# Value products of the second cross attention: four chunks in every fourth step instead of two in every second

## The chip, the cores and the metric

The program runs on one core of one Trainium2 chip. The metric is the device time of one execution in microseconds (us), lower is better. The kernel before takes 1412.52 us, the median of three runs (1412.51 to 1415.54).

## The reference, cut to what matters

The reference is a two-layer decoder block over 16 sequences of 56 tokens with 128 features. Each layer is self attention, cross attention over a context of 16 x 1500 tokens, and a mixture of experts. The change is in the second layer's cross attention: 16 heads of 8 features each, with a softmax over 1500 context tokens.

```python
def _L1_xattn_ref(q, k, v, W_q, b_q, W_k, b_k, W_v, b_v, W_o, b_o):
    qh = _split_heads(q @ W_q.T + b_q, bs)
    kh = _split_heads(k @ W_k.T + b_k, bs)
    vh = _split_heads(v @ W_v.T + b_v, bs)
    scores = jnp.einsum('bhqd,bhkd->bhqk', qh, kh) / jnp.sqrt(jnp.float32(D_K))
    weight = jax.nn.softmax(scores, axis=-1)
    attn = jnp.einsum('bhqk,bhkd->bhqd', weight, vh)
    concat = attn.transpose(0, 2, 1, 3).reshape(bs, -1, D_MODEL)
    return concat @ W_o.T + b_o
```

## The kernel before, in words

Nothing is scheduled by a planner: each engine has its own hand-written loop, and the loops meet at semaphores. The second cross attention is in late_tensor (TensorE, PE), late_scalar (ScalarE, ACT), late_vector (VectorE, DVE), late_gpsimd (POOL) and late_sync (SP, which issues transfers). All run the same count g = 0 to 195. With 12 chunks of 125 context tokens per sequence, g gives a pass b = g // 12 and a step c = g % 12; the text below calls them pass b and step c. The steps are pipelined over sequences. In pass b, PE does in each step:

- the score maxima of sequence b + 1 (L1085, two matmuls of 500 columns, into three PSUM banks in turn; a bank is free again when DVE's L1410 has reduced it);
- the scores of the chunk n = g - 4, four steps behind (LAG), in two halves (L1105, four matmuls, two PSUM banks; each half waits for ACT's exponential L1329 of the same half one chunk earlier);
- in steps 2, 3 and 4 one piece each of the key projection of sequence b + 2 (L1044), in steps 6, 8 and 10 one piece each of its value projection (L1050). All six use PSUM bank 7, one after the other. A key piece goes to ACT (L1295, high part), then to DVE (L1404, low part), and only then may PE write the next piece (waits on khi and klo in project);
- in step 0 a small transposition (L1093);
- the value products of finished chunks (product, L1119): four matmuls of 32 columns by 224, each into its own 32 rows of a PSUM bank, over the exponentials of one chunk. The trace records each of these matmuls twice, so one chunk is 8 records and two chunks are 16;
- in step 7 the sums of the previous sequence (sums, L1127, of the same shape), after which DVE normalises (L1456, L1457).

The exponentials lie in LATE_P = 5 buffers. POOL adds them up (L1234), and for chunk 1 of a sequence DVE does (L1433). A buffer is used again when its product and its addition are done. ACT also prepares queries in step 5 (L1313, four instructions) and sends maxima by two transfers in steps 0 and 1 (L1349). After the third key piece of step 4, SP issues the twelve transfers of stack (L1277), which set up the keys that the maxima of step 0 of the next pass wait for.

Of the kernel before, what the change touches and what calls it, by code (L numbers as in the profile page):

```python
# [71 lines left out]
def decoder_kernel(nc, t, out):  # L72
# [4 lines left out]
    with ctx:  # L77
# [959 lines left out]
        def late_tensor(pe):  # L1037
            m = la

            def keys(b, piece, bank):  # L1040

                if piece == 0:
                    pe.wait_ge(ld_late[b % 2], 16 * (b // 2 + 1))
                nc.tensor.matmul(PS[:, bank, 0:KB], xa_w[:, 1, :], late_ctx[b % 2][:, piece * KB:(piece + 1) * KB],  # L1044
                                 start=True, stop=True).then_inc(m["kmm"], 1)

            def values(b, piece, bank):
                for j in range(4):
                    c = 4 * piece + j
                    mm = nc.tensor.matmul(PS[0:KC, bank, j * 128:(j + 1) * 128],  # L1050
                                          late_ctx[b % 2][:, c * KC:(c + 1) * KC], xa_w[:, 2, :],
                                          start=True, stop=True)
                mm.then_inc(m["vmm"], 1)

            def project(b, piece):

                if piece == 0:
                    if b >= 2:
                        pe.wait_ge(m["nmlow"], b - 1)
                elif piece < 4:  # L1060
                    pe.wait_ge(m["khi"], 3 * b + piece)
                    pe.wait_ge(m["klo"], 3 * b + piece)
                else:
                    pe.wait_ge(m["vev"], 3 * b + piece - 3)
                if piece < 3:
                    keys(b, piece, 7)
                else:
                    values(b, piece - 3, 7)

            def maxima(b, u):  # L1070

                s, w = u // NKB, u % NKB
                if u == 0:
                    pe.wait_ge(m["stack"], 16 * 12 * (b + 1))
                    if b:
                        pe.wait_ge(m["qset"], b)
                if b == 0:
                    if u < NKB:
                        pe.wait_ge(m["qlo"], u + 1)
                    if u % (2 * NKB) == 0:  # L1080
                        pe.wait_ge(m["q0set"], u // (2 * NKB) + 1)
                if b or s:
                    pe.wait_ge(m["mx"], NKB * (8 * b + s - 1) + w + 1)
                at = (s // 2) * S2 + w * KB
                nc.tensor.matmul(PS[0:2 * S, w, 0:KB], late_q[b % 3][0:3 * QUAD, s * 2 * S:(s + 1) * 2 * S],  # L1085
                                 late_k[b % 3][0:3 * QUAD, at:at + KB], start=True, stop=True)\
                    .then_inc(m["mxmm"], 1)

            def turn_maxima(b):

                pe.wait_ge(m["nmsplit"], b + 1)
                pe.wait_ge(m["vev"], 3 * min(b + 2, B))
                nc.tensor.transpose(PS[0:8, 7, 0:2 * S], late_nm[b % 2],  # L1093
                                    ident[0:2 * S, 0:2 * S]).then_inc(m["nmtr"], 1)

            def scores(b, c, half):
                at = 2 * (NC * b + c) + half
                if c == 0 and half == 0:
                    pe.wait_ge(m["nmrow"], 2 * 16 * (b + 1))
                if at >= 2:  # L1100
                    pe.wait_ge(m["exp"], at - 1)
                for a in range(2):
                    j = 2 * half + a
                    first = min(j * 4 * S, HQ - SCOLS)
                    mm = nc.tensor.matmul(PS[0:KC, 3 + half, a * SCOLS:(a + 1) * SCOLS],  # L1105
                                          late_k[b % 3][:, j * S2 + c * KC:j * S2 + (c + 1) * KC],
                                          late_q[b % 3][:, first:first + SCOLS], start=True, stop=True)
                mm.then_inc(m["sc"], 1)

            def product(b, c):  # L1110
                n = NC * b + c
                if c == 0:
                    if b >= 2:
                        pe.wait_ge(m["norm"], b - 1)
                    pe.wait_ge(m["vev"], 3 * b + 3)
                pe.wait_ge(m["exp"], 2 * n + 2)
                for j in range(4):
                    r = slice(32 * j, 32 * j + 32)
                    mm = nc.tensor.matmul(PS[r, 5 + b % 2, 0:4 * S], late_v[b % 3][0:KC, c, r],  # L1119
                                          late_p[n % LATE_P][:, j * 4 * S:(j + 1) * 4 * S],  # L1120
                                          start=c == 0, stop=c == NC - 1)
                mm.then_inc(m["pv"], 1)
# [8 lines left out]
            def out_bias(first, last):  # L1131
                n = (last - first) * S
                nc.tensor.matmul(out_columns(first, last), xa_w[:, 3, :], xa_bv[:, 0:1].broadcast_to([128, n]),
                                 start=True, stop=False)
# [22 lines left out]
            def rest():  # L1157
                def project_queries(j, a, bank):
                    nc.tensor.matmul(PS[0:3 * QUAD, bank, 0:HALF],
                                     late_wq[:, j, :, :].rearrange("p r c -> p (r c)"),  # L1160
                                     XN[:, a * HALF:(a + 1) * HALF], start=True, stop=True).then_inc(m["qp"], 1)

                pe.wait_ge(xn_ready, 2 * 4 + 2)
                pe.wait_ge(m["wqrep"], 1)
                for j in range(4):
                    project_queries(j, 0, j)
                for c in range(NC):
                    maxima(0, 2 * c)
                    maxima(0, 2 * c + 1)
                    if c < 3:  # L1170
                        if c == 0:
                            pe.wait_ge(ld_late[1], 16)
                        pe.wait_ge(m["vev"], c + 1)
                        keys(1, c, 4 + c)
                    elif c < 7:
                        if c == 4:
                            pe.wait_ge(m["qlo"], 4)
                        if c > 4:
                            pe.wait_ge(m["klo"], 3 + c - 4)
                        project_queries(c - 3, 1, Q_BANKS[c - 3])  # L1180
                    elif c < 10:
                        if c == 7:
                            pe.wait_ge(m["klo"], 6)
                        else:
                            pe.wait_ge(m["qlo"], c - 3)
                        values(1, c - 7, V_BANKS[c - 7])
                pe.wait_ge(m["qlo"], 8)
                for g in range(NC * B + LAG):
                    b, c = g // NC, g % NC
                    n = g - LAG  # L1190
                    if b + 1 < B:
                        maxima(b + 1, 2 * c)
                        maxima(b + 1, 2 * c + 1)
                    if 0 <= n:
                        scores(n // NC, n % NC, 0)
                        scores(n // NC, n % NC, 1)
                    if b + 2 < B and c in (2, 3, 4):
                        project(b + 2, c - 2)
                    if b + 2 < B and c in (6, 8, 10):
                        project(b + 2, c // 2)  # L1200
                    if c == 0 and 0 <= b < B:
                        turn_maxima(b)
                    if n % 2:
                        for before in (n - 2, n - 1):
                            if before >= 0:
                                product(before // NC, before % NC)
                    if n >= NC and n % NC == SUM_STEP[n >= NC * (B - 1)]:
                        sums(n // NC - 1)
                    if b == B - 1 and c == 5:
                        pe.wait_ge(m["wo"], 1)  # L1210
                        out_bias(0, HB)
                        out_heads(0, HB, range(4))
                product(B - 1, NC - 1)
                out_bias(HB, B - 1)
                out_heads(HB, B - 1, range(1))
                sums(B - 1)
                out_heads(HB, B - 1, range(1, 4))
                out_bias(B - 1, B)
                out_heads(B - 1, B, range(4))
# [1009 lines left out]
```

## Time and profile before

| what | value |
|---|---|
| median of three runs | 1412.52 us |
| the profiled execution | 1414.38 us, its span 1412.6 us |
| one pass of the second cross attention (steps 0 to 11) | 1024.97 to 1050.37, 25.40 us |
| stretch of passes 1 to 13 | 921.09 to 1253.74 us of the span |
| PE busy over the whole span | 1337.2 us (95%) |
| DVE, ACT, POOL busy over the whole span | 74%, 61%, 52% |

The span is the time from the first to the last instruction, and the rest of the execution lies around it. An engine's busy time says little by itself here, since every engine waits at some step of a pass for another one; the timeline of one pass shows which wait ends last at each step.

### The profile page before, as it was taken

How to read it: one execution, taken by the hardware profiler on the slowest of the kernel's cores; microseconds unless marked ns; L12 is line 12 of the kernel's file. 1: busy time of each engine (PE TensorE's matmuls, PEld its weight loads, DVE VectorE, ACT ScalarE, POOL GpSimd, SP SyncE). 2: the span in 40 equal slices, each digit the busy share in tenths (PEclk: the TensorE clock that was granted, in tenths of full speed). 3: DMA queues.
4: the chain of work that ended last, by engine and by line, in shares of the span. 5: the costliest groups of instructions: out<-in, count | busy, mean ns of one | idle time of the engine just before them, and what ended most of it. 6: DMA issues, size and time to landing. Idle time of an engine off the chain costs nothing.

```text
span 1412.6 us, 25408 instructions
## 1 busy us (share of the span) xinstructions
PE 1337.2 (95%) x9220; PEld 1037.2 (73%) x9220; DVE 1051.9 (74%) x2127; ACT 863.9 (61%) x1849; POOL 735.0 (52%) x416
## 2 busy tenths in 40 slices
PE   7889999999999999999998987899999999999998
PEld 4548888888888888888875854566666666665687
DVE  6558778888778777888854577777778778785787
ACT  4537667666666666676632554466666666665675
POOL 5136443334444444433151374187887887884463
PEclk9999999999999999999998899899999999998999
DMA  3132222211122222221150130644645536440131
GB/s 86 60 94 52 57 58 58 53 39 41 47 56 58 52 57 58 57 58 28 44 160 2 59 77 25 142 119 103 140 111 120 144 88 147 97 96 2 59 109 42
DMA packets 71803, 104.39 MB, mean 74 GB/s; under 512 B 14670, under 2 KB 54934, under 8 KB 71550
## 3 DMA queue, kind: packets, MB, share of 16 engines
q1 hardware_dynamic: 60062, 91.39, 25.9%
q10 hardware_dynamic: 11616, 11.38, 2.9%
q8 instruction: 73, 1.20, 0.4%
q14 instruction: 52, 0.43, 0.1%
HBM read 63.65 MB, written 2.11 MB: 47 GB/s over the span
## 4 chain that ended last, share of the span: by engine, by line
PE 81%; DVE 9%; DMA 3%; ACT 3%; SPq 2%; issue 1%; ACTq 0%; POOL 0%; DVEq 0%; POOLq 0%
PE PS L702 10%; PE PS L716 6%; PE PS L690 5%; PE PS L1105 5%; PE PS L1085 5%; PE PS L1119 5%; PE PS L691 5%; PE PS L692 5%; PE PS L718 5%; PE PS L717 5%; PE PS L1044 3%; SPq L1277 2%; PE PS L1792 2%; PE PS L745 2%; PE PS L1794 2%; PE PS L1793 2%
## 5 line engine op out<-in xcount | busy, mean ns | idle before, releaser
L1234 POOL TENSOR_TENSOR QO_area<-QO_area,prob_a 125x896 f32<-125x896 f32 x150 | 315.2, 2101 | 100.2 <-DVE QO_area L1433 80.3
L868 ACT ACTIVATE HL<-PS 125x512 fp32r<-125x512 f32 (+1 forms) x384 | 206.6, 539 | 178.1 <-PE PS L702 161.3
L960 DVE TENSOR_TENSOR HL<-PS,HL 125x512 fp32r<-125x512 f32 (+1 forms) x384 | 238.1, 622 | 74.5 <-ACT HL L868 53.4
L1410 DVE TENSOR_REDUCE QO_area<-PS 112x1 f32<-112x500 f32 x384 | 237.4, 670 | 44.3 <-PE PS L1085 44.1
L1329 ACT ACTIVATE prob_a<-PS 125x448 f32<-125x448 f32 x384 | 187.6, 540 | 122.6 <-PE PS L1105 117.3
L775 POOL TENSOR_TENSOR HL<-ctx_area,ones 125x512 fp32r<-125x512 f32 (+1 forms) x64 | 93.0, 1453 | 245.4 <-PE PS L718 191.5
L1085 PE MATMUL PS<-HL 96*112 96x500 f32 x384 | 157.8, 480 | 16.9 <-DVE QO_area L1410 12.1
L716 PE MATMUL PS<-HL 125*128 125x512 f32 (+1 forms) x384 | 155.7, 405 | 2.2 <-DVE HL L960 1.7
L690 PE MATMUL PS<-HL 128*128 128x500 f32 x336 | 152.8, 455 | 4.3 <-DVE HL L930 3.9
L878 ACT ACTIVATE prob_a<-prob_a,neg_max 128x500 f32<-128x500 f32 x192 | 135.5, 707 | 25.3 <-DVE neg_max L952 24.0
L718 PE MATMUL PS<-HL 125*128 125x512 f32 (+1 forms) x384 | 140.4, 366 | 0.0
L717 PE MATMUL PS<-HL 125*128 125x512 f32 (+1 forms) x384 | 140.1, 365 | 0.0
L1105 PEld LDWEIGHTS PS<-HL 98*125 98x125 f32 x768 | 118.6, 190 | 27.8 <-ACT prob_a L1329 7.8
L1105 PE MATMUL PS<-HL 98*125 98x256 f32 x768 | 133.1, 293 | 2.8 <-ACT prob_a L1329 2.8
L691 PE MATMUL PS<-HL 128*128 128x500 f32 x336 | 130.9, 389 | 0.0
L692 PE MATMUL PS<-HL 128*128 128x500 f32 x336 | 130.6, 389 | 0.0
L702 PEld LDWEIGHTS PS<-ident,prob_a 128*125 128x125 f32 x768 | 113.4, 186 | 17.3 <-ACT prob_a L878 0.8
L1085 PEld LDWEIGHTS PS<-HL 96*112 96x112 f32 x384 | 60.8, 179 | 82.2 <-DVE QO_area L1410 56.7
L778 POOL TENSOR_TENSOR HL<-ctx_area,HL 125x512 fp32r<-125x512 f32 (+1 forms) x64 | 116.6, 1822 | 5.0
L702 PE MATMUL PS<-ident,prob_a 128*125 128x128 f32 x768 | 115.3, 272 | 0.4 <-ACT prob_a L878 0.4
L878 ACT ACTIVATE prob_b<-prob_b,neg_max 128x500 f32<-128x500 f32 x144 | 101.8, 707 | 0.0
L775 POOL TENSOR_TENSOR HL<-QO_area,ones 128x896 fp32r<-128x896 f32 x15 | 25.2, 1680 | 142.6 <-PE PS L692 129.0
(260 smaller groups left out, 2727.0 us busy)
## 6 DMA issues: line engine op xcount, KB each, us to landing
HL<-prob_b SPq DMA_DIRECT2D x128, 187.5 KB, 3.9
ctx_area<-in_ctx_T SPq DMA_DIRECT2D x16, 750.0 KB, 13.1
ctx_area<-in_ctx SPq DMA_DIRECT2D x16, 750.0 KB
HL<-ctx_area SPq DMA_DIRECT2D x64, 187.5 KB, 3.8
inv_area<-in_ctx_T SPq DMA_DIRECT2D x8, 750.0 KB, 4.1
prob_a<-in_ctx_T SPq DMA_DIRECT2D x8, 750.0 KB, 4.4
inv_area<-inv_kept ACTq DMA_DIRECT2D x16, 256.0 KB, 3.4
ctx_area<-in_L_ffn_W SPq DMA_DIRECT2D x16, 256.0 KB, 3.2
```

The source lines that it names most:

```text
L690: nc.tensor.matmul(dst, qH[b % 2][:, rows], kH[b % 2][:, cols], start=True, stop=False)
L702: mm = nc.tensor.transpose(PS[0:KC, 2 + k % 3, j * 128:(j + 1) * 128], tile_prob(GA * g + j)[:, k * KC:(k + 1) * KC], ident[:, :])
L716: nc.tensor.matmul(dst, v_hi, p_hi, start=k == 0, stop=False)
L717: nc.tensor.matmul(dst, v_lo, p_hi, start=False, stop=False)
L718: nc.tensor.matmul(dst, v_hi, p_lo, start=False, stop=k == NC - 1).then_inc(m["pv"], 1)
L868: nc.scalar.activation(pH[k % 3][0:KC, 0:width(g)], PS[0:KC, 2 + k % 3, 0:width(g)], ACT.Copy)\
L878: nc.scalar.activation(p, p, ACT.Exp, bias=neg_max[:, s:s + 1], accum_out=part_sum[:, s, j:j + 1]).then_inc(m["exp"], 1)
L960: nc.vector.tensor_tensor(pL[k % 3][0:KC, 0:width(g)], PS[0:KC, 2 + k % 3, 0:width(g)], pH[k % 3][0:KC, 0:width(g)].bitcast(fp32), ALU.sub ...
L1085: nc.tensor.matmul(PS[0:2 * S, w, 0:KB], late_q[b % 3][0:3 * QUAD, s * 2 * S:(s + 1) * 2 * S], late_k[b % 3][0:3 * QUAD, at:at + KB], star ...
L1105: mm = nc.tensor.matmul(PS[0:KC, 3 + half, a * SCOLS:(a + 1) * SCOLS], late_k[b % 3][:, j * S2 + c * KC:j * S2 + (c + 1) * KC], late_q[b % ...
L1234: nc.gpsimd.tensor_tensor(acc, acc, late_p[n % LATE_P], ALU.add).then_inc(m["padd"], 1)
L1410: nc.vector.tensor_reduce(late_part[b % 2][:, u // NKB, u % NKB:u % NKB + 1], PS[0:2 * S, u % NKB, 0:KB], AX, ALU.max).then_inc(m["mx"], 1)
```

## The change

The condition under which PE's loop does value products is changed. Before, in each step with odd n, it does the two chunks n - 2 and n - 1. Now, in each step with n % 4 == 3, it does the four chunks n - 4 to n - 1. As g = n + 4, products stood in steps 1, 3, 5, 7, 9 and 11 of a pass, and stand in steps 3, 7 and 11 now. The number of products is the same, and so is the order on ACT, DVE, POOL and SP.

```diff
@@ -1200,8 +1200,8 @@
                         project(b + 2, c // 2)
                     if c == 0 and 0 <= b < B:
                         turn_maxima(b)
-                    if n % 2:
-                        for before in (n - 2, n - 1):
+                    if n % 4 == 3:
+                        for before in range(n - 4, n):
                             if before >= 0:
                                 product(before // NC, before % NC)
                     if n >= NC and n % NC == SUM_STEP[n >= NC * (B - 1)]:
```

The first place is PE in steps 1 to 3 of a pass (L1085 maxima, L1105 scores, L1044 keys, L1119 products). Before:

```order
L1085 MATMUL PS<-HL 112x500 x2
L1105 MATMUL PS<-HL 125x256 x4
L1119 MATMUL PS<-prob_a,prob_b 32x224 x8
L1085 MATMUL PS<-HL 112x500 x2
L1105 MATMUL PS<-HL 125x256 x4
L1044 MATMUL PS<-prob_a,proj_w 128x500
L1085 MATMUL PS<-HL 112x500 x2
L1105 MATMUL PS<-HL 125x256 x4
L1044 MATMUL PS<-prob_a,proj_w 128x500
L1119 MATMUL PS<-prob_a,prob_b 32x224 x8
```

Now, at the same place:

```order
L1085 MATMUL PS<-HL 112x500 x2
L1105 MATMUL PS<-HL 125x256 x4
L1085 MATMUL PS<-HL 112x500 x2
L1105 MATMUL PS<-HL 125x256 x4
L1044 MATMUL PS<-prob_a,proj_w 128x500
L1085 MATMUL PS<-HL 112x500 x2
L1105 MATMUL PS<-HL 125x256 x4
L1044 MATMUL PS<-prob_a,proj_w 128x500
L1119 MATMUL PS<-prob_a,prob_b 32x224 x16
```

The products of step 1 have moved behind the second key piece of step 3.

The second place is PE in steps 5 to 7 (L1050 values, L1127 sums). Before:

```order
L1085 MATMUL PS<-HL 112x500 x2
L1105 MATMUL PS<-HL 125x256 x4
L1119 MATMUL PS<-prob_a,prob_b 32x224 x4
L1119 MATMUL PS<-prob_a,QO_area 32x224 x4
L1085 MATMUL PS<-HL 112x500 x2
L1105 MATMUL PS<-HL 125x256 x4
L1050 MATMUL PS<-proj_w,prob_a 125x128 x4
L1085 MATMUL PS<-HL 112x500 x2
L1105 MATMUL PS<-HL 125x256 x4
L1119 MATMUL PS<-prob_a,QO_area 32x224 x8
L1127 MATMUL PS<-QO_area,ones 32x224 x4
```

Now, at the same place:

```order
L1085 MATMUL PS<-HL 112x500 x2
L1105 MATMUL PS<-HL 125x256 x4
L1085 MATMUL PS<-HL 112x500 x2
L1105 MATMUL PS<-HL 125x256 x4
L1050 MATMUL PS<-proj_w,prob_a 125x128 x4
L1085 MATMUL PS<-HL 112x500 x2
L1105 MATMUL PS<-HL 125x256 x4
L1119 MATMUL PS<-prob_a,prob_b 32x224 x4
L1119 MATMUL PS<-prob_a,QO_area 32x224 x12
L1127 MATMUL PS<-QO_area,ones 32x224 x4
```

The products of step 5 have moved into step 7, ahead of the sums. Those of step 9 move into step 11 in the same way.

## Rows read from the trace of the kernel before

**Rows 1.** PE in three stretches; columns: us, PE busy (instructions), granted clock, DMA share, GB/s

```profile
921.09:1253.74 332.65, 315.75 (x2691) 0.99 0.50 118
...
1271.20:1281.00 9.80, 9.71 (x54) 0.52 0.01 3
876.00:892.00 16.00, 13.07 (x55) 1.00 0.59 126
```

**Rows 2.** The chain that ended last; columns: start us, us, what

```profile
1027.50 0.89 PE PS L1119 x16
1028.39 0.66 PE PS L1085 x2
...
1039.89 0.45 PE PS L1085 x2
...
1301.39 0.38 PE PS L1127 x8
```

**Rows 3.** The timeline, steps 1 to 3; columns: start us, us, what [idle before <-releaser]

```profile
1026.55 0.73 PEld L1105 LDWEIGHTS PS<-HL 98*125 98x125 f32 x4 [0.16 <-ACT prob_a L1329]
...
1027.09 0.63 ACTq L1349 DMA_DIRECT2D HL<-QO_area  x1
...
1027.84 0.54 ACT L1329 ACTIVATE prob_a<-PS 125x448 f32<-125x448 f32 x1 [0.78 <-PE PS L1105]
...
1028.28 0.54 ACT L1329 ACTIVATE prob_a<-PS 125x448 f32<-125x448 f32 x1
...
1029.37 1.00 PE L1044 MATMUL PS<-prob_a,proj_w 128*128 128x500 f32 x2
...
1031.12 0.74 DVE L1404 SCALAR_TENSOR_TENSOR ctx_area<-PS,xa_bias,prob_b 128x500 fp32r<-128x500 f32 x1 [1.02 <-ACT prob_b L1295]
...
1032.01 1.08 PE L1044 MATMUL PS<-prob_a,proj_w 128*128 128x500 f32 x2 [0.70 <-DVE ctx_area L1404]
```

**Rows 4.** The timeline, steps 4 to 6 of the same pass

```profile
1034.94 1.00 PE L1044 MATMUL PS<-prob_a,proj_w 128*128 128x500 f32 x2
...
1036.69 0.74 DVE L1404 SCALAR_TENSOR_TENSOR ctx_area<-PS,xa_bias,prob_b 128x500 fp32r<-128x500 f32 x1 [0.95 <-ACT prob_b L1295]
...
1037.34 2.42 DVE L1410 TENSOR_REDUCE QO_area<-PS 112x1 f32<-112x500 f32 x4
...
1037.54 1.59 ACT L1313 ACTIVATE HL<-QO_area,quad_mask 96x224 fp32r<-96x224 f32 x4
...
1038.06 0.17 PEld L1085 LDWEIGHTS PS<-HL 96*112 96x112 f32 x1 [0.20 <-DVE QO_area L1410]
...
1039.03 0.95 ACT L1329 ACTIVATE prob_a<-PS 125x448 f32<-125x448 f32 x2
```

**Rows 5.** The timeline, step 7 to the next step 0

```profile
1042.15 1.56 DVE L1456 RECIPROCAL QO_area<-PS 128x224 f32<-128x224 f32 x1 [0.21 <-PE PS L1127]
...
1044.05 2.42 DVE L1410 TENSOR_REDUCE QO_area<-PS 112x1 f32<-112x500 f32 x4
...
1044.77 0.49 PE L1085 MATMUL PS<-HL 96*112 96x500 f32 x1 [0.48 <-DVE QO_area L1410]
...
1046.49 0.64 SPq L1277 DMA_DIRECT2D HL<-ctx_area  x1
...
1050.37 0.27 PEld L1085 LDWEIGHTS PS<-HL 96*112 96x112 f32 x2 [0.36 <-DMA HL<-ctx_area]
```

**Rows 6.** The page's DMA issues; columns: what, count, KB each, median us to landing

```profile
HL<-ctx_area SPq DMA_DIRECT2D x64, 187.5 KB, 3.8
```

**Rows 7.** Waits from 921 to 1253.8 us; columns: us in total, times, longest

```profile
PEld PS L1085 <- DMA HL<-ctx_area: 8.5, 14, 2.1
```

**Rows 8.** The timeline of PE after its three longest idle times noted here

```profile
921.09 0.71 PE L1085 MATMUL PS<-HL 96*112 96x500 f32 x2 [1.68 <-DMA HL<-ctx_area]
...
999.64 0.48 PE L1085 MATMUL PS<-HL 96*112 96x500 f32 x1 [1.18 <-DMA HL<-ctx_area]
...
1271.29 0.76 PE L1085 MATMUL PS<-HL 96*112 96x500 f32 x1 [1.88 <-DVE QO_area L1410]
```

## Prediction

> **What bounds the kernel now.** I read the stretches by engine first, then the chain that ended last, then the timeline of one pass, and last the transfers. In passes 1 to 13 PE is busy 315.75 of 332.65 us at a clock of 0.99 [rows 1]; one pass takes 332.65 / 13 = 25.59 us. So the stretch looks like PE's own, and whatever PE saves should show. The chain of waits says the same of most steps. The timeline shows where it is not so: three places in each pass at which PE waits for a chain over ACT and DVE that no product takes part in, and one transfer.
>
> - In step 3 the second key piece starts at 1032.01, after 0.70 of idle, when DVE's L1404 is done; L1404 itself had waited 1.02 for ACT [rows 3].
> - In step 6 the second maximum waits for DVE's L1410 at 1038.06, although two chunks of products stood in step 5, just ahead [rows 4].
> - In step 9 the second maximum waits 0.48 for L1410, which stands behind the normalisation in DVE's queue [rows 5].
> - In step 0 the keys of the next pass arrive just in time: the last of the twelve transfers is issued at 1046.49 and lands 3.8 later [rows 5, 6], at 1050.29, and PE's first load starts at 1050.37 with that transfer as the last releaser [rows 5].
>
> **The change, part by part.** A visit is one stretch of products. Sixteen records take 0.89 in the chain [rows 2], and eight records of the same shape that follow others without a change take 0.38. So two chunks are 0.76 of work and 0.13 of entry; the two maxima behind a visit take 0.66 where 0.45 is usual, so leaving costs 0.21 [rows 2]. One visit less saves 0.34, and a chunk pair that moves takes its 0.76 along. Each pass loses three of its six visits: steps 1, 5 and 9. What counts is whether the time freed there is used before the next fixed wait.
>
> Steps 0 to 3. Without the visit in step 1, PE is at the scores of step 2 some 1.1 earlier. These need the exponentials of step 1. ACT starts them at 1027.84 and 1028.28, because it issues a transfer until 1027.09 + 0.63 = 1027.72 ahead of them [rows 3]; the change moves none of this. The second ends at 1028.28 + 0.54 = 1028.82. The scores of one half take about 0.73 / 2 = 0.37 with the hand-over (the four loads at 1026.55, also after a wait for ACT [rows 3]). So the first key piece starts at about 1029.19 instead of 1029.37: of the 1.1, 0.18 is left. It goes down the chain over ACT and DVE, which are idle and follow, to the second piece at 1031.83. Behind that stands the visit with 0.76 more. Steps 0 to 3 come to +0.76 - 0.18 = +0.58. Bounds: 0, if the key chain moves up by all that the visit took, and +0.76, if ACT's second transfer holds it where it is. I take +0.58, near the rows.
>
> Steps 4 to 7. From the third key piece at 1034.94 the chain runs over ACT to L1404 at 1036.69, then to the four reductions from 1037.34 on, and the first of these frees the bank of the maximum at 1038.06 [rows 4]. That is 3.12 after the key piece, with no product in it. Taking the visit out of step 5 makes PE wait some 1.1 in step 6 and moves 1038.06 by nothing. ACT cannot help either: it goes from queries at 1037.54 for 1.59 straight to the exponentials at 1039.03 [rows 4]. The visit in step 7 then carries 0.76 more, and the sums, DVE's normalisation at 1042.15 and the wait at 1044.77 [rows 5] all follow it. So +0.76. Bounds: +0.42, if the entry and exit saved still show somewhere, and +0.86.
>
> One wait is newly late here: ACT's first value copy in step 6 needs the last product of the sequence before, which moves from step 5 to step 7. It is the first chunk of that visit, so ACT is held until some 0.5 of the visit's 1.65 is done. Then ACT has the copy and 0.95 of exponentials [rows 4] ahead of it, while PE has 1.1 of the visit, 0.38 of sums and 0.66 of maxima [rows 2], 2.1 in all, before it needs them; the copy of 512 columns would have to take over 1.1 to show. I cost it at nothing; if that cover were gone it would cost up to 0.4 a pass.
>
> The Trainium skill, TensorEngine Tiling (Array Packing), PSUM Bottleneck, says that tiling speeds up TensorE and not the evacuation of PSUM. Here the reductions at 0.6 each agree with it: they set when step 6 goes on.
>
> Steps 8 to 11. After 1044.77 PE runs steps 9 and 10 without products. It reaches the second maximum of step 10 about 0.3 before the third of the reductions that began at 1044.05 (four take 2.42, so at 1045.87 [rows 5]), and the scores behind it about 0.15 before their exponentials. That is 0.44 of new waits against 0.34 saved: +0.10. Bounds: -0.34, with no wait, and +0.50.
>
> A pass comes to 0.58 + 0.76 + 0.10 = +1.44, and thirteen passes to 18.7.
>
> Transfers. Fourteen waits of PE's loads for these keys sum to 8.5; the longest, 2.1, is at the start of pass 1 [rows 7]. Of the other 6.4, 13 x 0.36 = 4.7 is the ordinary gap after a visit [rows 5], and 1.7 is lateness, nearly all of it the 1.18 at 999.64 [rows 8]. From step 4 to step 0 a pass becomes 0.86 longer, which hides most of this: -1.3.
>
> Pass 0 has few products, and its move is hidden under 1.68 of idle at 921.09 [rows 8]: 0. In the last two passes at most six visits merge, each worth between -0.34 and +0.76, so -2.0 to +4.6; PE waits for DVE and ACT there in any case, and I take +0.5.
>
> Sum: 18.7 - 1.3 + 0.5 = +17.9. Against the profiled execution's 1414.4 that is 1432.3; this execution stands 1.9 above the median of the runs, so I predict **1430.4 us**.
>
> **The rivals.**
>
> 1. Faster: the visits saved show in full. 48 visits x 0.34 = 16.3, so 1396. For it speaks PE's share of 95% [rows 1]. Against it, the transfer: it is issued after step 4's L1404 and lands 0.08 before PE needs it, so nothing from step 4 to step 0 can shrink by more than that. Only step 1's visit can pay, 13 x 0.34 = 4.4, which gives 1408. It decides if the key chain moves up with PE. The Trainium skill, TensorEngine Tiling (Array Packing), Key Properties, says that a change of tiling mode drains TensorE; the 0.13 and 0.21 of rows 2 agree, and by this rule alone the change would gain.
> 2. No difference: the waits swallow what is saved and no more, as the moved 0.76 finds idle time in steps 3 and 7. 1412.5. For it speaks that PE does wait 0.70 in step 3; against it, that the visit stands behind that wait and not in it [rows 3].
> 3. Slower by half: the key chain moves up fully and steps 8 to 11 keep some saving, so some +0.8 a pass. 13 x 0.8 - 1.3 + 0.5 = +9.6, 1422.
> 4. Much slower: the clock falls. After 1.88 of idle [rows 8] the clock was 0.52 for 9.8 us [rows 1], which costs about 4.9 of full-speed work; once a pass that is 13 x 4.9 = +64, with the rest 1494. Against it: the longest wait that I find, in step 6, is about 1.1, no longer than the 1.18 at 999.64, in a stretch with a mean clock of 0.99; and 876 to 892 us kept 1.00 with PE busy 13.07 of 16.
>
> **How the numbers follow.** Forecast 0.73, rival 1 0.05, rival 2 0.06, rival 3 0.10, rival 4 0.06. The sum of the pass bounds is +0.08 to +2.12, so +1 to +27 us before the transfers. The range leaves out rivals 1, 2 and 4 and the outer parts of the bounds: 1419 to 1437, that is +0.6 to +1.9 a pass. A measurement of this kernel tells 0.3%, or 4.2 us, from no change. Faster has rival 1, 0.05; the same has rival 2, 0.06; slower has the rest, 0.89.
>
> **What would show it.** A pass, from one small transposition L1093 to the next, is about 26.8 us instead of 25.4. In step 3 the second key piece still waits for L1404, by about as much as now. In step 6 the second maximum waits for L1410 for about 1 us, not 0.20. Visits are three a pass, 32 records in about 1.65. PE's wait for the transfers in step 0 is gone, since they land some 0.9 early. I am wrong if passes get shorter, if step 6 starts its second maximum sooner after step 4's key piece than 3.1 us, or if the clock falls in passes 1 to 13.

## The result, and the profile after

The changed kernel takes 1434.7 us (median of 4 runs, 1429.13 to 1440.21) against 1412.86 us for the kernel before beside it. The ratio is 1.015, with a 95% interval of 1.0109 to 1.0192. So it is slower, by 21.8 us where 17.9 were forecast, and inside the range of 1419 to 1437. Its profiled execution took 1440.21 us, its span 1438.4; this is the slowest of the four runs, and the part below on the end of the kernel bears on that.

The stretch of passes 1 to 13, by engine, answers to [rows 1]; columns as there.

```profile
921.34:1272.37 351.03, 316.71 (x2692) 0.99 0.47 111
```

PE's busy time hardly changed (316.71 against 315.75), while the stretch grew from 332.65 to 351.03. The granted clock is 0.99 in both. What was added is idle time of PE. That the visits are half as many cannot be seen in its busy time, since the records overlap. These bounds are PE's first loads of passes 1 and 14; counted from transposition to transposition, as in the table below, the passes grow by 17.6 and not by 18.4, since PE runs at the lower clock at the start of pass 1 in the changed kernel.

The chain that ended last, in one pass of the changed kernel, answers to [rows 2].

```profile
1038.46 1.65 PE PS L1119 x32
1040.11 0.64 PE PS L1085 x2
...
1042.80 0.74 DVE ctx_area L1404
1043.54 0.60 DVE QO_area L1410
1044.14 0.04 issue
1044.18 0.48 PE PS L1085
```

Four chunks take 1.65, that is 4 x 0.38 and 0.13 of entry, and the maxima behind them 0.64, 0.19 above the usual 0.45: a visit saved is worth 0.32, close to the 0.34 that it was priced at. But in step 6 the chain now leaves PE and runs over DVE's L1404 and L1410.

The timeline of steps 1 to 3 answers to [rows 3].

```profile
1031.53 0.26 PE L1093 MATMUL PS<-ident,QO_area 112*8 112x112 f32 x1
...
1032.62 0.63 ACTq L1349 DMA_DIRECT2D HL<-QO_area  x1
...
1033.38 0.54 ACT L1329 ACTIVATE prob_a<-PS 125x448 f32<-125x448 f32 x1 [0.78 <-PE PS L1105]
...
1033.97 0.73 PEld L1105 LDWEIGHTS PS<-HL 98*125 98x125 f32 x4 [0.87 <-ACT prob_a L1329]
...
1034.74 1.00 PE L1044 MATMUL PS<-prob_a,proj_w 128*128 128x500 f32 x2
...
1037.38 1.08 PE L1044 MATMUL PS<-prob_a,proj_w 128*128 128x500 f32 x2 [0.70 <-DVE ctx_area L1404]
```

The loads of the scores in step 2 wait 0.87 for exponentials that begin right after ACT's transfer. The second key piece waits 0.70 for L1404, as before. The first key piece starts 3.21 after the pass's transposition (L1093), and the second 5.85; in the kernel before the transposition is at 1025.99, and the pieces start 3.38 and 6.02 after it. So the key chain gains 0.17.

Steps 4 to 7 answer to [rows 4].

```profile
1041.05 1.00 PE L1044 MATMUL PS<-prob_a,proj_w 128*128 128x500 f32 x2
...
1044.18 0.48 PE L1085 MATMUL PS<-HL 96*112 96x500 f32 x1 [0.97 <-DVE QO_area L1410]
...
1047.57 0.60 ACT L1302 ACTIVATE QO_area<-PS 125x512 f32<-125x512 f32 x1 [1.47 <-PE PS L1119]
1048.06 0.97 ACT L1329 ACTIVATE prob_a<-PS 125x448 f32<-125x448 f32 x2
...
1049.43 0.64 PE L1105 MATMUL PS<-HL 98*125 98x256 f32 x4
```

The second maximum of step 6 starts 3.13 after the third key piece (3.12 before) and now waits 0.97 for it. ACT's value copy L1302 waits 1.47 for the visit of step 7; its exponentials end at 1049.03, before PE comes to the scores of step 8 at 1049.43, so that wait stays hidden.

Step 7 to the next step 0 answers to [rows 5].

```profile
1049.02 1.56 DVE L1456 RECIPROCAL QO_area<-PS 128x224 f32<-128x224 f32 x1 [0.97 <-PE PS L1127]
...
1051.64 0.48 PE L1085 MATMUL PS<-HL 96*112 96x500 f32 x1 [0.49 <-DVE QO_area L1410]
...
1052.81 0.17 PEld L1085 LDWEIGHTS PS<-HL 96*112 96x112 f32 x1 [0.31 <-DVE QO_area L1410]
...
1057.33 0.27 PEld L1085 LDWEIGHTS PS<-HL 96*112 96x112 f32 x2 [0.36 <-issue]
```

DVE waits 0.97 for the sums where it waited 0.21. The wait of step 9 is as before, and step 10 has the new one of 0.31 for its bank. At step 0 no transfer is named any more; only the 0.36 that stands behind every visit is left. Over passes 4 to 13 PE's first load of step 0 starts 0.98 after the last of the twelve transfers has landed (median); in the kernel before it is 0.04.

The starts of PE's first load in steps 0, 4 and 8 divide a pass (medians over passes 4 to 13, worked out from the timeline; the pass is from one transposition to the next, median of passes 1 to 13):

| kernel | steps 0 to 3 | 4 to 7 | 8 to 11 | pass | passes 1 to 13 |
|---|---|---|---|---|---|
| before | 8.90 | 8.10 | 8.35 | 25.41 | 332.7 |
| changed | 9.55 | 8.86 | 8.43 | 26.85 | 350.2 |
| e1_step5to7 | 8.90 | 8.86 | 8.34 | 26.10 | 340.6 |
| e2_step1to3 | 9.55 | 8.10 | 8.34 | 26.03 | 339.8 |
| e3_step9to11 | 8.90 | 8.11 | 8.44 | 25.52 | 334.4 |
| e4_sums_first | 8.90 | 8.10 | 8.31 | 25.38 | 331.7 |
| e5_after_sums_early | 9.55 | 8.86 | 7.71 | 26.11 | 340.9 |
| e7_sums_and_stack | 8.90 | 8.11 | 8.22 | 25.22 | 328.7 |
| e9_after_sp_sends | 8.79 | 8.86 | 8.43 | 26.09 | 339.7 |
| e10_best | 8.17 | 8.11 | 8.26 | 24.49 | 320.0 |
| e11_after_all | 8.79 | 8.87 | 7.72 | 25.36 | 331.4 |

Of the 25.8 us between the two profiled spans, passes 1 to 13 hold 17.6. The rest lies around them: what stands ahead of pass 0 is 1.0 shorter, pass 0 is 2.1 longer, pass 14 is 2.2 shorter, and from pass 15 to the end it is 141.2 instead of 131.8.

In pass 0 of the changed kernel SP issues the twelve key transfers at the same times behind the transposition as before (the first at 12.84 and the last at 21.80, against 12.85 and 21.82), but the last piece of them lands 1.3 later. PE waits 2.49 for it where it waited 1.68 [rows 8], and then runs at a granted clock of 0.50, the lower of its two levels:

```profile
921.34 1.18 PE L1085 MATMUL PS<-HL 96*112 96x500 f32 x2 [2.49 <-DMA HL<-ctx_area]
```

PE's stretch from that first load to the transposition, in the kernel before and in the changed one (columns as in [rows 1]):

```profile
921.09:922.11 1.02, 1.02 (x7) 1.00 0.69 265
```

```profile
921.34:923.17 1.83, 1.83 (x7) 0.50 0.07 30
```

The profiles of e5, e8 and e9 below have the same long pass 0, 29.2 to 29.5 us against 27.4 in the kernel before; e11, which sends the keys' high part first, has 26.3. Why the last piece lands later stays open.

### The profile page after: what moved, and what is told of

The parts are those of the page before. It is cut to its first block, busy times and chain, and to the rows that moved or that the text cites. A ratio compares the mean times of both kernels' runs of the same rounds, so it can differ in the third digit from the quotient of the medians.

```text
span 1438.4 us, 25408 instructions
## 1 busy us (share of the span) xinstructions
PE 1344.8 (93%) x9220; PEld 1046.9 (73%) x9220; DVE 1049.0 (73%) x2127; ACT 864.1 (60%) x1849; POOL 735.7 (51%) x416
## 4 chain that ended last, share of the span: by engine, by line
PE 79%; DVE 10%; ACT 4%; issue 2%; DMA 1%; SPq 1%; POOL 1%; ACTq 1%; POOLq 0%; DVEq 0%
PE PS L702 10%; PE PS L716 6%; PE PS L690 6%; PE PS L1119 5%; PE PS L718 5%; PE PS L691 5%; PE PS L692 5%; PE PS L717 5%; PE PS L1105 5%; PE PS L1085 4%; PE PS L1044 3%; PE PS L1792 2%; PE PS L745 2%; PE PS L1794 2%; PE PS L1793 2%; DVE QO_area L1410 2%
## 5 line engine op out<-in xcount | busy, mean ns | idle before, releaser
L1234 POOL TENSOR_TENSOR QO_area<-QO_area,prob_a 125x896 f32<-125x896 f32 x150 | 315.3, 2102 | 118.4 <-DVE QO_area L1433 98.4
L1410 DVE TENSOR_REDUCE QO_area<-PS 112x1 f32<-112x500 f32 x384 | 236.0, 670 | 41.8 <-PE PS L1085 41.6
L1085 PE MATMUL PS<-HL 96*112 96x500 f32 x384 | 159.0, 475 | 28.8 <-DVE QO_area L1410 24.6
L1105 PE MATMUL PS<-HL 98*125 98x256 f32 x768 | 141.8, 302 | 10.2 <-ACT prob_a L1329 10.2
L878 ACT ACTIVATE prob_a<-prob_a,neg_max 128x500 f32<-128x500 f32 x192 | 135.5, 706 | 26.3 <-DVE neg_max L952 24.9
L1105 PEld LDWEIGHTS PS<-HL 98*125 98x125 f32 x768 | 120.4, 193 | 41.7 <-ACT prob_a L1329 20.3
L702 PEld LDWEIGHTS PS<-ident,prob_a 128*125 128x125 f32 x768 | 113.5, 186 | 17.4 <-ACT prob_a L878 0.9
L1085 PEld LDWEIGHTS PS<-HL 96*112 96x112 f32 x384 | 63.3, 180 | 83.3 <-DVE QO_area L1410 54.2
## 6 DMA issues: line engine op xcount, KB each, us to landing
HL<-prob_b SPq DMA_DIRECT2D x128, 187.5 KB, 3.9
HL<-ctx_area SPq DMA_DIRECT2D x64, 187.5 KB, 3.8
```

Source lines behind the costliest of these rows:

```text
L702: mm = nc.tensor.transpose(PS[0:KC, 2 + k % 3, j * 128:(j + 1) * 128], tile_prob(GA * g + j)[:, k * KC:(k + 1) * KC], ident[:, :])
L878: nc.scalar.activation(p, p, ACT.Exp, bias=neg_max[:, s:s + 1], accum_out=part_sum[:, s, j:j + 1]).then_inc(m["exp"], 1)
L1234: nc.gpsimd.tensor_tensor(acc, acc, late_p[n % LATE_P], ALU.add).then_inc(m["padd"], 1)
L1410: nc.vector.tensor_reduce(late_part[b % 2][:, u // NKB, u % NKB:u % NKB + 1], PS[0:2 * S, u % NKB, 0:KB], AX, ALU.max).then_inc(m["mx"], 1)
```

## The experiments

The theory on trial: the visit saved is worth 0.34 each time, but PE then waits for three chains that no product takes part in, and the pair of chunks (0.76) moves behind the wait. The rival: a visit of four chunks costs something in itself.

### One part of the change at a time

e1, e2 and e3 move one visit each and leave the others as before.

```diff
-                    if n % 2:
-                        for before in (n - 2, n - 1):
+                    if n % 2 and n % NC != 1:            # e1; e2: != 9; e3: != 5
+                        for before in range(n - (4 if n % NC == 3 else 2), n):   # e2: == 11; e3: == 7
```

> The kernel before with only the visit of step 5 moved into step 7. Theory (fixed chains over ACT and DVE, each with its own price): the whole pair moves behind a wait that does not shorten, +0.73 to +0.76 a pass, a pass of 26.1 us instead of 25.4; in step 6 the second maximum waits for L1410 about 0.97 instead of 0. Thirteen passes give +9.7, less about 1.3 of transfer lateness that is hidden: about +8.5 us in all. Rival (a long visit costs something in itself, whichever step it is in): a third of the 1.47 that the three together cost, +0.49 a pass, +6.4 us.

> The kernel before with only the visit of step 1 moved into step 3. Theory: the key chain moves up by 0.16 and the pair moves behind it, +0.6 a pass, a pass of 26.0 us, all of it between step 0 and step 4; +7.6 us over thirteen passes. The transfer of the keys still lands just in time for step 0. Rival (equal thirds): +0.49 a pass, +6.4 us.

> The kernel before with only the visit of step 9 moved into step 11. Theory: 0.34 of visit saved against 0.44 of new waits, +0.05 to +0.10 a pass, so 0 to +1.5 us, no difference that can be measured. Rival (equal thirds): +0.49 a pass, +6.4 us.

Measured: e1 1419.23 us against 1412.56, ratio 1.0053 (1.0022 to 1.0084). e2 1424.28, ratio 1.0080 (1.0054 to 1.0106). e3 1416.82, ratio 1.0026 (1.0009 to 1.0044). By the table each changes its own third and nothing else: +0.76, +0.65 and +0.09, together 1.50, against 0.76 + 0.65 + 0.08 = 1.49 for the whole change. Equal thirds of 0.49 are ruled out. The waits stand where they were expected. PE's timeline in e1, step 6:

```profile
1040.29 0.48 PE L1085 MATMUL PS<-HL 96*112 96x500 f32 x1 [0.97 <-DVE QO_area L1410]
```

and in e2, step 2 and the second key piece of step 3:

```profile
1031.22 0.94 PE L1105 MATMUL PS<-HL 98*125 98x256 f32 x4 [0.48 <-ACT prob_a L1329]
...
1034.64 1.08 PE L1044 MATMUL PS<-prob_a,proj_w 128*128 128x500 f32 x2 [0.72 <-DVE ctx_area L1404]
```

As whole times, e1 came out 1.8 below, e2 4.1 above and e3 at least 2.8 above what was expected. In the one profile of e2 and of e3, passes 1 to 13 account for only 7.1 and 1.7 us of the 11.7 and 4.3. The remainder is not explained; runs of one kernel differ by as much (e3 from 1411.51 to 1419.41).

### Is step 4 to step 0 bound by the transfers?

e4 has the sums ahead of the products in step 7, in the kernel before.

```diff
+                    if n >= NC and n % NC == SUM_STEP[n >= NC * (B - 1)]:
+                        sums(n // NC - 1)
                     if n % 2:
                         for before in (n - 2, n - 1):
                             if before >= 0:
                                 product(before // NC, before % NC)
-                    if n >= NC and n % NC == SUM_STEP[n >= NC * (B - 1)]:
-                        sums(n // NC - 1)
```

> The kernel before with the sums of step 7 ahead of that step's products instead of behind them; the visits are unchanged. DVE can normalise 0.76 earlier and PE's 0.48 wait in step 9 goes away. Theory (the twelve transfers bound the way from step 4 to step 0): the time comes back as a wait of about 0.5 to 0.7 for the transfers at step 0, the pass stays at 25.3 to 25.4 us, 0 us in all. Rival (the transfers only happen to land then, PE's own work is the bound): -0.5 to -0.7 a pass, a pass of 24.8 us, -7 to -9 us.

Measured: 1410.95 us, ratio 0.9997 (0.9977 to 1.0018), a pass of 25.38. PE's loads for the maxima, from step 9 to the next step 0:

```profile
1048.53 0.17 PEld L1085 LDWEIGHTS PS<-HL 96*112 96x112 f32 x1 [0.49 <-DVE QO_area L1410]
...
1054.45 0.27 PEld L1085 LDWEIGHTS PS<-HL 96*112 96x112 f32 x2 [0.69 <-DMA HL<-ctx_area]
```

The load in step 9 waits 0.49 where it waited 0.80, and the load at step 0 waits 0.69 where 0.36 is usual. What was won comes back as a wait for the transfer.

e5 does the same in the changed kernel, with the sums right behind the first chunk of step 7.

```diff
                                 product(before // NC, before % NC)
-                    if n >= NC and n % NC == SUM_STEP[n >= NC * (B - 1)]:
-                        sums(n // NC - 1)
+                            if before == n - 4 and n >= NC and n % NC == SUM_STEP[n >= NC * (B - 1)]:
+                                sums(n // NC - 1)
```

> The changed kernel with the sums of step 7 right behind the first of the four chunks (the one they need) instead of behind all four. Theory: DVE normalises up to 1.1 earlier, PE's wait in step 9 (0.49 in the profile, about 0.7 of work time) goes, and as the keys for step 0 land 0.94 early in the changed kernel the time is really won: steps 8 to 0 shrink by 0.7 to 0.9, a pass of about 26.1 instead of 26.85 us, -9 to -11 us against the changed kernel. The same move won nothing in the kernel before, where step 0 waits for the transfers. Rival (step 9 waits for something else, or step 0 is bound all the same): a pass of 26.85, 0 us.

Measured: a pass of 26.11 us, -0.74, all of it in steps 8 to 11 (8.43 to 7.71); passes 1 to 13 are 9.3 us shorter than in the changed kernel. The time is 1431.52 us (1418.54 to 1432.38), ratio 1.0104 (1.0067 to 1.0140) to the kernel before; between the medians it is only 3.2 us below the changed kernel, and the two intervals overlap, so the gain is seen in the passes and not in the whole times. Nearly the same edit wins nothing where the transfers bind and 0.74 a pass where they land early.

e7 adds to e4 that the transfers of the high part go first.

```diff
                 sp.wait_ge(m["khi"], 3 * (b + 1))
-                sp.wait_ge(m["klo"], 3 * (b + 1))
...
-                for j in range(4):
-                    for r, half in enumerate((late_kH, late_kH, late_kL)):
+                for r, half in enumerate((late_kH, late_kH, late_kL)):
+                    if r == 2:
+                        sp.wait_ge(m["klo"], 3 * (b + 1))
+                    for j in range(4):
```

> The kernel before with the sums ahead of the products in step 7 and, besides, the eight transfers of the keys' high part issued as soon as that part is ready, ahead of the four that need the low part. Theory (the transfers bound step 4 to step 0, and the sums alone won nothing for that reason): the transfers land up to 0.75 earlier, so now the 0.5 to 0.7 of step 9 is won: a pass of 24.7 to 24.9 instead of 25.4 us, -6 to -9 us against the kernel before. Rival (another bound of the same length holds the pass): 25.3 to 25.4, 0 us.

Measured: 1408.2 us, ratio 0.9969 (0.9952 to 0.9985), a pass of 25.22. That is a gain, but 0.19 a pass where 0.5 to 0.7 was expected. In this run SP has issued the last transfer 7.7 us after the first, against 9.0 before (medians of passes 4 to 13), yet they land 0.99 us apart, against 0.93. The first is issued 0.81 earlier in the pass, but the last lands 13.5 us after it instead of 12.8, so only 0.13 is left at the end. The stretch is bound by how fast the transfers run, and issuing them earlier hardly helps.

### What delays the scores of step 2?

e9 is the changed kernel with the two transfers of the maxima issued by SP, behind load(b + 2), instead of by ACT.

```diff
+            def send_maxima(b):
+                sp.wait_ge(m["nmcopy"], b + 1)
...
             for b in range(B):
                 stack(b)
                 if b + 2 < B:
                     load(b + 2)
+                if b:
+                    send_maxima(b - 1)
...
```

> The changed kernel with the two transfers of the maxima in steps 0 and 1 issued by SP instead of ACT. Theory: in the changed kernel the scores of step 2 wait 0.87 for exponentials that ACT starts late because it issues a transfer for 0.63 ahead of them. Without that the wait falls to 0.1 or 0.2, the first key piece of step 2 comes 0.6 to 0.75 earlier and with it the whole chain: steps 0 to 4 take 8.8 to 9.0 instead of 9.56, a pass of 26.1 to 26.3 us, -7 to -9 us against the changed kernel. Rival (the loss of steps 0 to 3 is the longer visit itself): 26.85 a pass, 0 us.

Measured: 1422.68 us, ratio 1.0083 (1.0051 to 1.0116); steps 0 to 3 take 8.79 and a pass 26.09 us, -0.76. The waits of the scores' loads for exponentials, first in the changed kernel (923 to 1272 us), columns us in total, times, longest:

```profile
PEld PS L1105 <- ACT prob_a L1329: 12.6, 23, 1.2
```

and in e9 (923 to 1250 us), whose edit moves that line of ACT to L1344:

```profile
PEld PS L1105 <- ACT prob_a L1344: 1.9, 12, 0.2
```

So ACT's transfer was what held step 2. Without it steps 0 to 3 take 0.11 less with the long visit than they do in the kernel before; the kernel before with SP's transfers alone was not run, so this does not say that a long visit costs nothing there.

### The end of the kernel

e8 is the changed kernel with pairs again in the last two passes; e12 is the kernel before with fours in the last two passes alone.

```diff
-                    if n % 4 == 3:
-                        for before in range(n - 4, n):
+                    if n % 4 == 3 if n < NC * 14 - LAG else n % 2:          # e12: n > NC * 14 - LAG
+                        for before in range(n - (4 if n < NC * 14 - LAG else 2), n):
```

> The changed kernel up to pass 13, with pairs in every second step again in the last two passes. Theory: passes 1 to 13 stay at 26.85 us each, +17.6 us against before, and what the changed kernel loses behind them (141.2 us from the transposition of pass 15 to the end, against 131.8) is due to its long stretches without products there, in which PE waits for ACT and the granted clock falls; with pairs the way from pass 15 to the end is 132 to 134 us again, and the time is +15 to +18 us, about 1429. Rival (the end is slower for another reason, set by the passes before): still 139 to 142 us behind pass 15, 1434 in all.

> The kernel before with four chunks a visit in the last two passes alone. Theory: passes 1 to 13 as before (25.4 us), and the way from the transposition of pass 15 to the end 134 to 141 us instead of 131.8, since PE stands idle more between long visits there and its clock falls: +2 to +9 us, with more spread between runs than the kernel before has. Rival (the end is slower because of the passes before): 131 to 133 us, 0 us.

Measured: e8 1430.81 us, ratio 1.0117 (1.0092 to 1.0142), passes 1 to 13 at 350.4 us and the end at 131.9. e12 1414.61 us (1408.35 to 1421.98), ratio 1.0010 (0.9983 to 1.0038), passes 1 to 13 at 332.7 and the end at 138.7. PE in the first 14 us of pass 15 (columns as in [rows 1]), in the changed kernel:

```profile
1296.00:1310.00 14.00, 12.54 (x68) 0.62 0.01 1
```

and in e8:

```profile
1296.00:1310.00 14.00, 13.05 (x103) 1.00 0.01 2
```

In the changed kernel the clock had fallen before, after this idle time of PE in step 9 of pass 14, and fell again after the second row's:

```profile
1289.09 0.48 PE L1085 MATMUL PS<-HL 96*112 96x500 f32 x1 [1.43 <-DVE QO_area L1410]
...
1299.68 2.64 PE L1105 MATMUL PS<-HL 98*125 98x256 f32 x8 [0.95 <-ACT prob_a L1329]
```

e8 has the first of these falls too, after 1.52 of idle time, but not the second: its longest wait from 1296 to 1310 us is 0.40.

```profile
1290.49 0.48 PE L1085 MATMUL PS<-HL 96*112 96x500 f32 x1 [1.52 <-DVE QO_area L1410]
```

The profiles agree that fours in the last two passes go with a slow end, 134.7 to 141.2 us from the transposition of pass 15 on in the changed kernel, e5, e9, e11 and e12, and pairs, in before, e4, e7, e8 and e10, with 131.5 to 133.4. PE in that stretch in the kernel before, the changed kernel, e8 and e12:

```profile
1280.76:1412.60 131.84, 120.46 (x706) 0.98 0.18 56
```

```profile
1297.23:1438.40 141.17, 129.23 (x706) 0.91 0.17 53
```

```profile
1297.66:1429.60 131.94, 120.47 (x706) 0.98 0.17 57
```

```profile
1276.26:1414.90 138.64, 126.36 (x706) 0.93 0.17 54
```

Length times granted clock is 128.5 to 129.3 in all four, so in these profiles the clock accounts for the slow end. As times this isn't settled: e12's interval holds no change, and e8's overlaps with that of the changed kernel. In the profile of the kernel before the clock fell in pass 14 instead (26.0 us there, 22.1 in e12), so that from pass 14 to the end the two differ by only about 3 us. And the changed kernel's profiled run has the lowest mean clock of its four, 0.971 against 0.978 to 0.982, so its 9.4 us need not be typical.

### Versions that go after the chains

e11 is the changed kernel with the remedies of e5, e7 and e9 together. e10 is the kernel before with the sums first, the high part first and SP's transfers, and with the visit of step 1 moved into step 2, behind the first key piece:

```diff
-                    if n % 2:
-                        for before in (n - 2, n - 1):
+                    if n % 2 and n % NC != 9 or n % NC == 10:
+                        for before in (n - 2, n - 1) if n % 2 else (n - 3, n - 2):
```

> The changed kernel (four chunks a visit) with the remedies of two chains at once: SP issues the transfers of the maxima, the sums stand behind the first chunk of step 7, and the keys' high part is sent first. Theory: steps 0 to 4 take 8.8, step 4 to step 0 16.5, a pass of 25.3 to 25.4 us, the same as in the kernel before; with the lower clock at the end 0 to +6 us against the kernel before. Rival (long visits cost something besides the chains): 25.8 or more a pass.

> The kernel before (two chunks a visit) with four moves at once: SP issues the two transfers of the maxima, the visit of step 1 stands in step 2 behind the first key piece, the sums of step 7 stand ahead of the products, and the keys' high part is sent first. Theory: the scores of step 2 no longer wait for ACT, the visit lies in the time in which PE waits for L1404 ahead of the second key piece, so steps 0 to 4 take 8.0 to 8.2 instead of 8.9; step 4 to step 0 stays with the transfers at 16.2 to 16.4. A pass of 24.2 to 24.5 us, -11 to -15 us against the kernel before, about 1399. Rival (the pass is PE's own work): the same work and visits, 25.2 as with the sums and the transfers alone, -3 us.

Measured: e11 1411.38 us, ratio 0.9992 (0.9966 to 1.0017), a pass of 25.36: with the three remedies, visits of four come out even with the kernel before. Pairs with the same three remedies were not run (e7, without SP's transfers, has 25.22), so it isn't shown that fours cost nothing. The transfers bind again in part: in five of passes 4 to 13 PE's first load of step 0 starts 0.04 after the last landing, in the others 0.14 to 0.82. e10 1398.11 us (1393.49 to 1403.03), ratio 0.9902 (0.9863 to 0.9940), a pass of 24.49: faster than both kernels. Its chain that ended last, steps 2 to 4:

```profile
1020.32 0.84 PE PS L1044 x2
1021.16 0.89 PE PS L1119 x16
1022.06 0.63 PE PS L1085 x2
1022.69 0.47 PE PS L1105 x4
1023.16 0.84 PE PS L1044 x2
```

A visit now stands between the first two key pieces, and PE goes from one to the other without a wait for L1404. That is the use of time that the change under study missed. Its share of the gain is not isolated, since e10 makes four changes; against e11, which has much the same three remedies with fours, steps 0 to 3 are 0.62 and steps 4 to 7 0.76 shorter, and steps 8 to 11, in front of the transfers, 0.54 longer.

## Why the prediction was right

- **The price of a visit** (0.34 forecast, 0.32 by the rows after) and of a pair of chunks (0.76) held: 32 records took 1.65 = 4 x 0.38 + 0.13. The Trainium skill, TensorEngine Tiling (Array Packing), Key Properties, says that changing the tiling mode drains TensorE; the 0.13 and the 0.64 - 0.45 = 0.19 behind the visit agree with it. By that rule alone the change would have gained; e1 and e2 show that the time saved in steps 5 and 1 went into waits.
- **Steps 0 to 3** were forecast at +0.58 and measured at +0.65. The mechanism was shown by e2 and e9: the row at 1027.84 [rows 3] names PE's L1105 for ACT's idle time, but with the transfers on SP the wait of the scores went. The key chain gained 0.17 in the pass shown, as forecast (0.18); the medians of the whole stretch leave 0.76 - 0.65 = 0.11 of it.
- **Steps 4 to 7** were forecast at +0.76 and measured at +0.76; e1 alone gives the same. The wait that was costed at nothing (ACT's value copy) was there, 1.47 long, and hidden with 0.4 to spare.
- **Steps 8 to 11** were forecast at +0.10 and measured at +0.08 to +0.09.
- **The transfers**: e4 and e5 show by nearly one edit in two kernels that step 4 to step 0 was bound by them before and is not after. They were forecast to land 0.9 early and land 0.98 early. Their lateness, 1.3 forecast, is within what the sum for passes 1 to 13 leaves: 18.7 - 1.3 = 17.4 forecast, 17.6 measured.
- **Pass 0 and the end** were the mis-sized terms: nothing and +0.5 in the forecast. Pass 0 has +2.1: the forecast hid its move under PE's wait for the transfers, but their last piece landed later, and the clock fell behind the longer wait. From there the profiled execution has -2.2 in pass 14 and +9.4 from pass 15 on. The forecast counted visits there and not the clock. It named the clock as a rival for passes 1 to 13, where it stayed at 0.99, and priced none of it for the passes where PE waits most.
- **The number**: by the profile passes 1 to 13 and pass 0 hold 19.7 us, and the medians differ by 21.8. The other 2.1 cannot be split, since only the slowest of the four runs was profiled. That 1434.7 lies inside the range owes something to its width: the range was made from the bounds of a pass, and neither pass 0 nor the clock at the end was in it.
- Rival 1 (the saving shows) fell with e1 to e3: no move of a visit gained anything by itself. Rival 2 (no difference) fell with the measured ratio, rival 3 (half the price) with the table, and rival 4 (the clock falls once a pass) with the granted clock of 0.99 in passes 1 to 13.

## What to carry to other kernels

Before work is gathered into fewer, longer pieces, look at what each small piece stands in front of: where the next thing waits for a chain over other engines, the piece was free there, and at its new place it is not. Then look whether a transfer ends just in time for the next round; if it does, nothing won inside that round counts until the transfer is shorter. In this kernel the fastest version placed a piece inside a wait, with three other edits (e10), and merging with the remedies of three chains (e11) came out even with the kernel before.

## What the runs showed of the hardware

SBUF to SBUF transfers of 187.5 KB on one queue landed 0.93 us apart where SP issued the twelve over 9.0 us (the kernel before), and 0.99 us apart where it issued them over 7.7 us in another order (e7). ACT spent 0.63 us on issuing one small transfer, and the exponential behind it started 0.13 after the end of the issue (1033.38 against 1032.62 + 0.63 in the changed kernel). L1433 on DVE took 1.08 us in the 14 passes of the kernel before in which POOL was idle meanwhile, and longer in the two in which POOL's L1234 was still running at its start: 2.14 with 1.19 of overlap at 1265.45, and 2.77 with 1.82 of overlap at 1288.66 (spans on POOL are rough).

```profile
1286.17 4.32 POOL L1234 TENSOR_TENSOR QO_area<-QO_area,prob_a 125x896 f32<-125x896 f32 x2
...
1288.66 2.77 DVE L1433 TENSOR_TENSOR QO_area<-prob_a 125x896 f32<-125x896 f32 x1 [6.66 <-ACT prob_a L1329]
```
